# Layer 2's entrance in an attention and expert kernel: ten matmuls whose result nobody reads

### What is the reference?

```python
def _L1_xattn_ref(q, k, v, Wq, bq, Wk, bk, Wv, bv, Wo, bo, ln_g, ln_b):
    ...
    qn = _layer_norm(q, ln_g, ln_b)
    qp = qn @ Wq.T + bq
    kp = k @ Wk.T + bk
    vp = v @ Wv.T + bv
    ...
    scores = jnp.einsum('bhqd,bhkd->bhqk', qh, kh) * scale
    attn = jax.nn.softmax(scores, axis=-1)
    out = jnp.einsum('bhqk,bhkd->bhqd', attn, vh)
    ...
x = x + _L0_xattn_ref(_layernorm(x, axis=-1), ctx_1024, ctx_1024, mask_SxS2_ik0, ...)
x = x + _L0_ffn_ref(_layernorm(x, axis=-1), ...)      # 16 experts of 96 and a shared one
x = x + _L1_xattn_ref(_layernorm(x, axis=-1), ctx_1024, ctx_1024, ...)
x = x + _L1_ffn_ref(_layernorm(x, axis=-1), ...)      # 8 experts of 256
```

### What does the change do?

Three matmuls are put ahead of `down0(1, 5)`, layer 1's last down projection, in the bank that unit (1, 4) of the experts used. In layer 2's loop one, one, two, two and one matmul are put at the end of steps 3, 4, 5, 6 and 7, each step's behind the wait of `keep_out_busy`. Each matmul is of 128 x 128 weights with 512 columns, in bf16, as the ones that are there already.

```diff
             score_rows(HEADS + 2, 0)
+            keep_busy(up_bank(unit(1, 4)), 3)
             down0(1, 5)
             score_rows(HEADS + 2, 1)
 
             attention(1, [
                 (34, lambda: up1(0, 0)),
                 (8, lambda: transpose_tokens("a1n", 1)),
+                (3, lambda: keep_out_busy(1)),
+                (4, lambda: keep_out_busy(1)),
+                (5, lambda: keep_out_busy(2)),
+                (6, lambda: keep_out_busy(2)),
+                (7, lambda: keep_out_busy(1)),
                 (8, lambda: keep_out_busy(3)),
```

### Where does the old version spend its time?

How to read it: one execution, slowest core, us unless ns; L and a number is a source line. 1 busy time by engine, 2 the same in 40 slices (tenths; PEclk the granted TensorE clock), 3 DMA queues, 4 the chain that set the end, 5 groups by cost and what they waited for, 6 DMA issues and landing times.

```text
span 250.8 us, 5117 instructions
## 1 busy us (share of the span) xinstructions
PE 223.2 (89%) x1656; PEld 139.1 (55%) x1656; DVE 185.7 (74%) x578; ACT 156.0 (62%) x228; POOL 79.8 (32%) x228
## 2 busy tenths in 40 slices
PE   2979889999999999989897889999988989989980
PEld 1563445555554658977686444455444447757770
DVE  6688776776777476678658997888765657789974
ACT  6676797767775771432233458777776674696670
POOL 4581444456522100100201153444422033352521
PEclk9999999999999999999999999999999999999998
DMA  7778799910110038700051683300000000000000
GB/s 218 254 217 183 211 141 190 330 47 6 60 63 3 3 76 164 140 0 0 3 137 52 235 268 98 95 4 0 4 0 3 0 1 3 1 0 3 0 21 22
DMA packets 18181, 20.41 MB, mean 81 GB/s; under 512 B 1554, under 2 KB 15610, under 8 KB 17826
## 3 DMA queue, kind: packets, MB, share of 16 engines
q1 hardware_dynamic: 17578, 19.16, 29.5%
q10 hardware_dynamic: 576, 0.94, 1.2%
HBM read 15.90 MB, written 4.19 MB: 80 GB/s over the span
## 4 chain that ended last, share of the span: by engine, by line
PE 58%; DVE 17%; ACT 8%; issue 8%; DMA 4%; POOL 2%; SPq 1%; DVEq 0%; POOLq 0%; ACTq 0%
PE bank L387 10%; PE bank L462 9%; PE bank L440 8%; PE bank L436 5%; PE bank L635 4%; PE bank L580 3%; PE bank L560 3%; DVE row_max L888 3%; PE bank L561 3%; ACT probs L1407 2%; PE bank L600 2%; DVE st L1074 2%; PE bank L393 2%; DMA aw<-in_attn_w 2%; ACT k_stack L1374 2%
## 5 line engine op out<-in xcount | busy, mean ns | idle before, releaser
L1407 ACT ACTIVATE probs<-bank 128x1024 f32<-128x1024 f32 x64 | 64.5, 1024 | 16.1 <-PE bank L440 11.0
L885 DVE CUSTOM_DVE_ANT_0 discard<-bank,bias_q 128x512 bf16<-128x512 f32 x64 | 42.5, 690 | 16.0 <-PE bank L387 14.5
L387 PE MATMUL bank<-k_stack,q_stack 72*128 72x512 bf16 x128 | 47.3, 383 | 4.1 <-DVE row_max L888 1.6
L888 DVE TENSOR_REDUCE row_max<-bank 128x1 f32<-128x512 f32 x64 | 42.0, 687 | 9.2 <-PE bank L387 5.6
L440 PE MATMUL bank<-q_stack,k_stack 102*128 102x256 bf16 x256 | 43.7, 272 | 0.2 <-ACT q_stack L1392 0.2
L462 PE MATMUL bank<-probs,v_ext 128*32 128x256 f32 x512 | 37.4, 388 | 0.6 <-ACT probs L1407 0.2
L440 PEld LDWEIGHTS bank<-q_stack,k_stack 102*128 102x128 bf16 x256 | 24.8, 98 | 17.2 <-issue 1.4
L1392 ACT COPY q_stack<-bank 6x512 bf16<-6x512 bf16 x32 | 18.5, 579 | 21.7 <-PE bank L409 21.6
L1648 POOL CAST max_part<-row_max 128x4 bf16<-128x4 f32 x32 | 6.2, 195 | 76.0 <-DVE row_max L888 44.4
L387 PEld LDWEIGHTS bank<-k_stack,q_stack 72*128 72x128 bf16 x128 | 12.2, 96 | 23.6 <-DVE row_max L888 9.6
L436 PE MATMUL bank<-bias_k,idb 128*128 128x512 bf16 x64 | 24.3, 380 | 0.5 <-ACT probs L1407 0.3
(11 more groups left out here) (193 smaller groups left out, 364.1 us busy)
## 6 DMA issues: line engine op xcount, KB each, us to landing
k_stack<-k_bounce SPq DMA_DIRECT2D x9, 384.0 KB
q_bounce<-q_part SPq DMA_DIRECT2D x12, 192.0 KB, 2.5
k_bounce<-early SPq DMA_DIRECT2D x4, 384.0 KB, 2.7
experts_w<-in_wu SPq DMA_DIRECT2D x1, 1024.0 KB, 4.8
early<-in_wu SPq DMA_DIRECT2D x1, 1024.0 KB, 7.4
experts_w<-in_wg SPq DMA_DIRECT2D x1, 816.0 KB, 13.3
experts_w<-in_wu SPq DMA_DIRECT2D x1, 816.0 KB, 15.6
experts_w<-in_wd SPq DMA_DIRECT2D x1, 768.0 KB, 16.4
```

What stands on the lines that cost most here:

```text
L387: mm(bank[:, qt, :], q_stack[0:STACK, b, h, qt * 128:(qt + 1) * 128], k_stack[0:STACK, b, h, :], start=True, stop=True).then_inc(for_max, 1)
L885: ins = dve.tensor_tensor_reduce(discard[:, qt, :], bank[:, qt, :], bias_q[:, qt, :], 1.0, LOWEST, ALU.add, ALU.max, o)
L888: ins = dve.tensor_reduce(o, bank[:, qt, :], AX.X, ALU.max)
L1407: act.activation(probs[:, n % (2 * HG), :], bank[:, at:at + 2, :].rearrange("p a n -> p (a n)"), ACT.Exp, scale=SCALE).then_inc(exp_done, 1)
```

### How fast was the old version?

| | before |
|---|---|
| median of the runs | 252.47 us |
| the profiled execution, its own time | 252.55 us |
| its span | 250.8 us |
| its mean granted TensorE clock | 0.995 |
| TensorE matmuls, busy | 223.2 us (89%) |
| VectorE, busy | 185.7 us (74%) |
| ScalarE, busy | 156.0 us (62%) |

### Faster or slower?

Slower: a run takes 0.6% more time than it did.

The kernel after takes 254.13 us (median of 43 runs, 253.39 to 255.65) against 252.35 us for the kernel before (42 runs, 251.60 to 255.13): a ratio of 1.006, with a 95% interval of 1.0046 to 1.0073. On 252.35 us that is 1.5 us more, between 1.2 and 1.8. The profiled execution took 255.0 us, with a span of 252.4 us and a mean granted clock of 0.994.

A forecast was written before the change was run, and what follows sets the result against it. The prediction took VectorE, not TensorE, to bound the kernel where the change acts. It added 0.7 us for step 3's wait and 0.1 us for step 5's two matmuls, less a little, forecasting 253.2 us, range 252.3 to 254.2.

The forecast's parts named there:

- the sum: Whole kernel: 0.7 us for step 3's wait plus 0.1 us for step 5's two matmuls, 0.8 us less a little.
- What bounds the entrance: Around layer 1's last down projection and layer 2's loop: VectorE sets the pace, busy 3.00 of 3.00 us, TensorE's matmuls 2.32.
- The three matmuls ahead of the last down projection: Before layer 1's last down projection: their 0.65 us fit into the 0.99 us in which TensorE waits for VectorE.
- The wait at step 3: End of step 3: TensorE waits until about 141.55 us, row scores come late, VectorE stands idle some 0.7 us.
- step 5's two: End of step 5 in layer 2's loop: two matmuls, 0.43 us, slightly longer than the wait they fill, costing 0.1 us.
- steps 4, 6 and 7: Layer 2's loop: matmuls of 4 and 7 fall into row-maximum waits, 6's delays work needed later; no cost in the total.
- less a little: After the entrance: VectorE cannot make the delay good up to 148 us, so nearly all 0.8 us reaches the end.
- No slow clock to give back: Whole kernel: granted clock is 1.00 in every profile slice but the last, so the new matmuls gain nothing.

### Why was the prediction right, and where its sum fell short?

The prediction was slower by 0.8 us, 253.2 us within 252.3 to 254.2. It was slower, by 1.5 us (1.2 to 1.8), at 254.13 us. The range held it by 0.07 us; the sum was about half of the difference. The direction and the part at the entrance were worked out. That the range reached far enough for the rest is luck, as nothing in the prediction stood for it.

**What bounds the entrance.** The entrance is the stretch from layer 1's last down projection to step 8's transpose. The prediction said that VectorE sets the pace there, so that work of TensorE in its waits is free and a late row score is not. This held. The three matmuls ahead of the last down projection, run alone, left that stretch at 9.83 us, as before, and TensorE still waited 0.34 us behind them.

**The wait at step 3.** The prediction put 0.7 us on it: TensorE, which had been 0.4 us ahead of VectorE's additions to the residual, now waits for them, and issues an unread matmul before the row scores that VectorE needs next. This is the main cause of the measured outcome, the largest part of it that is shown, and it was right in kind and in size. With step 3's matmul and its wait alone that stretch took 10.55 us and not 9.83, 0.72 us more, and VectorE was idle for 0.70 us behind its additions. The wait alone, with no matmul added, cost 0.51 us. The whole change without the wait, with all ten matmuls, gave 0.50 us of the stretch's 0.87 back, and its median was 0.57 us lower, at 253.56 us.

**The other matmuls of the loop.** The prediction gave 0.1 us to step 5's two and nothing to steps 4, 6 and 7. With the six of steps 4 to 7 alone the stretch grew by 0.15 us, and the five row maxima of that place took 3.29 us instead of 3.14, the same as in the whole change: the last of them waits for row scores that stand behind step 5's two. The place was right, and 0.1 us was a little small.

**Nothing is made good later.** The prediction let the delay pass to the end less a little. From step 8's transpose to the end it was 103.1 us in both profiles, so all of it passed.

**The step that failed is the sum's silence on the rest of the kernel.** It took the time to change by the entrance alone. The entrance gives 0.72 + 0.15 = 0.87 us, and 1.5 us were measured. The other 0.6 us lie ahead of the entrance, as far as the spans tell: in all executions whose granted clock did not fall, the median span is 250.6 us for the kernel before (63 executions) and 252.1 us for the change (44), which is 1.5 us, and from step 8's transpose on ten profiles of full clock agree to less than 0.1 us. The profiles of before and of the change show 0.81 us there: the down projection ahead of every added matmul started at 135.56 and at 136.37 us. Most of this difference is there from the first matmul, which waits for the attention weights and started at 4.65 us before and at 5.22 us after.

That much goes with the number of matmuls added, wherever they stand: the first matmul started between 4.38 and 4.65 us in six profiles of kernels with at most six more, and between 4.96 and 5.28 us in five profiles with nine or more, two of these with all of them at TensorE's very end. So it is likely that a program that is longer by nine matmuls or more gets its first weights some 0.5 us later; no run shows by what way. The execution times neither confirm nor exclude it. Ten matmuls at the end brought 0.3 us, with an interval from 0.3 us less to 1.0 us more; twenty gave 252.58 us against 252.42 with executions of fallen clock left out; a kernel against itself came out 0.37 us apart. Neither the three leading matmuls nor the six of steps 4 to 7 bring the 0.6 us when run alone (252.66 and 252.44 us against 252.40). The last down projection besides moved between 136.85 and 138.63 us in ten profiles, by more than the first matmul did. Why the stretch ahead of the entrance is longer stays open.

A last part lies outside the span. The device time is longer than the span by 1.75 to 1.85 us in all 74 executions of the kernel before, and by more than 1.95 us in 20 of the 44 of the change, by 2.93 at most; in the mean that is 0.25 us more. The prediction had no term for it, and its cause is open too. So the means add up like this: 0.87 us at the entrance, 0.65 us ahead of it (the mean spans are 1.52 us apart) and 0.25 us outside the span, less the 0.26 us that executions of fallen clock add to the kernel before, are the 1.5 us measured. With those executions left out the difference is 1.8 us.

**No slow clock to give back.** The prediction read that off one profile, and for the profiled execution it was true. For the kernel it was wrong: in 11 of 74 executions of the kernel before the granted clock fell, and in the 44 of the change it never did. Such executions took 1.8 us more in the median, so this is worth about 0.3 us in the mean (11/74 of 1.8) and little in the median; the last section has the numbers.

### What carries over to other kernels?

An unread matmul costs what it does to the instructions behind it, not its own 0.22 us: look for the wait that it brings along, ask whether the condition is already true when TensorE gets there, and give the matmul a bank that is free by then; here the wait was more than two thirds of step 3's cost. Before counting on a clock that is full in a profile, look at the granted clock of all executions. For differences below half a per cent, cut the traces at two instructions that stand around the change: this stretch repeated to 0.01 us, while medians of the same kernel, of twelve executions and of 23, differed by 0.37. And read the start of the profile too: the first matmul started 0.57 us later in the change, ahead of anything that had been edited.

### What did the runs show of the hardware that was not expected?

**The clock falls in some executions, without a long idle time of TensorE.** The kernel with twenty matmuls at the end was profiled in such an execution; windows of it, set 1.0 us later than those of the kernel before, as its last down projection starts at 138.82 us and not at 137.82 (engines, then granted clock, DMA share, GB/s):

```profile
139.00:143.00 4.00, 3.54 (x25) 2.28 (x24) 3.46 (x7) 1.30 (x2) 0.59 (x4) 1.00 0.50 143
143.00:146.00 3.00, 2.32 (x13) 1.05 (x13) 3.00 (x7) 2.07 (x4) 0.87 (x5) 1.00 1.00 410
...
147.00:148.00 1.00, 1.00 (x4) 0.37 (x4) 0.90 (x2) 0.20 (x1) 0.40 (x1) 0.50 1.06 350
148.00:150.00 2.00, 1.85 (x6) 0.83 (x6) 1.99 (x5) 1.83 (x3) 1.43 (x5) 0.50 1.05 288
...
152.00:153.00 1.00, 1.00 (x8) 0.40 (x10) 0.44 (x1) 0.23 (x1) 0.00 (x0) 0.50 0.00 0
153.00:156.00 3.00, 3.00 (x25) 1.20 (x18) 1.36 (x4) 2.71 (x4) 0.79 (x4) 0.86 0.01 3
```

The clock column (third from the right) is 0.50, half speed, which is 1.2 GHz, from 147 us to past 153 us, and full again after that. Ahead of the fall TensorE's matmuls were busy 3.54 of 4 us and then 2.32 of 3, in short pieces between waits for VectorE; the longest idle time in this stretch is 0.99 us. In the profile of the kernel before the same work has the same busy times, and the clock stayed full:

```profile
138.00:142.00 4.00, 3.54 (x25) 2.28 (x25) 3.46 (x7) 1.30 (x2) 0.59 (x4) 1.00 0.49 141
142.00:145.00 3.00, 2.32 (x13) 1.05 (x13) 3.00 (x7) 2.07 (x4) 0.87 (x5) 1.00 1.00 415
```

So these rows do not tell why it fell in the one execution and not in the other. From step 8's transpose to the end the execution with the fall took 105.2 us and not 103.1: the fall cost about 2 us. The Trainium skill, TensorE: Matmul & The Clock Gate, section "A second HAM failure mode: psum-queue depth-cycling", tells of a kernel in which frequent short idle times between groups of matmuls make the clock go back and forth; this trace agrees so far as it shows one fall and return, with no idle time above 1 us ahead of the fall.

The counts point to the entrance's gaps, though only this one fall was seen in a trace. In the kernel before, 11 of 74 executions had a mean granted clock of 0.990 or less, against 0.993 to 0.998 in the others, and took 253.4 to 255.0 us; in the kernel before timed again it was 2 of 12. With the three leading matmuls alone it was 1 of 12 (256.39 us), with the wait alone 3 of 12, with step 3 and its wait alone 2 of 8. The kernels with matmuls at TensorE's end keep the clock full there too (1.00 from 248 us to the end with ten, 0.58 before), so their other executions have 0.997 to 1.00; against these, 1 of 12 with ten and 4 of 12 with twenty lie at 0.987 to 0.993 and took 254.1 to 255.8 us. In every kernel that has the six matmuls of steps 4 to 7 it was none: 0 of 44, of 6, of 8 and of 12. Their part in it rests on these 70 executions, and no trace shows the chip's reason. The six alone took 252.44 us against 252.40 in executions of full clock: by these counts, of the change's ten matmuls, those are the ones that bought something, and they cost 0.15 us of the entrance.

**A wait in TensorE's stream holds all matmuls behind it, also those that need nothing of what it waits for.** With the wait alone the row scores, which need nothing of the additions, started at 140.61 us, behind the additions' end at 140.55 us. The Trainium skill, TensorE: Matmul & The Clock Gate, section "Step-by-step: what each phase is for", says that matmuls stay in program order and only weight loads are pulled ahead; the trace agrees, and here the weight load of the row scores waited as well.
